# VectorE gets its own order of jobs within a step of a fused attention and feed-forward kernel

## The chip, the cores and the metric

The kernel runs on one core of a Trainium2 chip. The metric is the device time of one execution in microseconds (us). TensorE is called PE in the rows below, VectorE DVE, ScalarE ACT, GpSimd POOL, and SyncE, which issues most of the transfers, SP.

## The reference

One transformer layer on 8 batches of 128 tokens with 512 features, all in float32.

```
x = x + xattn(layernorm(x), ctx)        # 16 heads, dk = 8, 4 "superposed" components m
    q, k, v = proj(W) + interfere(...)  # y + 0.1 * amp * einsum('bhsdi,hij->bhsdj', y, interference)
    scores  = einsum('bhqdm,bhkdm->bhqkm', q, k) / sqrt(8);  softmax over k
    out     = einsum('bhqkm,bhkdm->bhqdm', weights, v) @ Wo.T + bo
x = x + ffn(layernorm(x))               # W_down( silu(W_gate x) * (W_up x) ), 1376 hidden units
```

## The kernel before

Each float32 operand of a large product is split in two parts: a high part, a copy rounded to a shorter format by ScalarE, and a low part, the difference, made by VectorE (`low`). A product is then three matmuls for each block of 128 of the contracted dimension: high by high, high by low, low by high (`product`, L887). "A low half" below is that difference of VectorE.

**Steps.** `plan()` writes down by hand at which step each job is done. Steps -2 and -1 prepare weights and batch 0. Steps 0 to 63 are the attention, 8 batches by 8 pairs of heads. In step g TensorE makes the raw scores of pair g (L952) for the row maxima, and the scores of pair g-5, with the maximum subtracted, for the exponential (L961). VectorE reduces the raw scores to maxima (L759, two passes, 1.28 us) at the head of each step; ScalarE takes the exponential (L590); TensorE multiplies weights and V (L984). The scores of step g+1 use the PSUM banks that the reduction of step g reads, so they wait for it. The small maxima of four heads are transposed ("shift"), copied by ScalarE and written by GpSimd's queue into `Qst` (L546).

**Jobs.** Behind the scores each step has a list of jobs `at[g]`, sorted by the tuple `WITHIN`, and each engine walks the same list and does its own part of each job:

- `proj`: a projection on TensorE, PSUM bank 5, evicted by VectorE with its bias into `kq` (L812); `stack`, one step later, transposes `kq` (L1046), and ScalarE and VectorE make the high and low part.
- `norm_out`: TensorE transposes the unnormalised outputs (L1055); VectorE takes the reciprocal of the sums (L832) and multiplies (L835) into `on`, in two pieces for each batch.
- `oT`, `xT`, `x2T`: TensorE transposes (L1059, L1041, L1063), ScalarE copies the high half, VectorE makes the low half (L715). `out`, or its first half `half_out`, multiplies `oT` with Wo.
- `ffw`: ScalarE makes the high part of a piece of feed-forward weights (L568), VectorE the low part (L720).
- `gate n`, `up n`: the products of the first five feed-forward blocks, n = 0 to 4, placed among the attention steps 55 to 74. ScalarE takes the tanh of the gate (L575); VectorE evicts the gate (L736) and the up product (L744); `h` and `hl` (one step after `up`) split the result.
- `norm`, `xn`, `resid`, `stats2`, `norm2`: layer norm and residual on VectorE.

All engines take their instructions in the order of the program and wait on counting semaphores: `dve_done` counts VectorE's evictions, and `DONE[job]` is the count that a waiter needs. PSUM banks 6 and 7 are handed in turn to the transposes (`BANK`), and a job of TensorE waits until VectorE or ScalarE has finished the job that had its bank before (`BEFORE`). Bank 5 holds projections, `out`, `gate 0`, `up 0`, `gate 1` and `up 1`.

Behind the steps, a loop over the other 17 feed-forward blocks has TensorE do `down(n - 5)` (L1079), gate n and up n. `down(0)` writes banks 4 to 7 in the order t = 0 to 3 and needs the last job in each: bank 6 had `oT` of batch 7, bank 7 had `x2T` of batch 7, which is the first VectorE job of step 75 before.

Of the kernel before, what the change touches and what calls it, by code (L numbers as in the profile page):

```python
# [39 lines left out]
def region_last(r):  # L40
# [7 lines left out]
                split_ctx=-5, cin=-4, half_k=-1, proj_k=0, stack_k=1, load_k=3, half_v=5, proj_v=6)  # L48
# [12 lines left out]
WITHIN = ("shift", "norm", "xn", "resid", "stats2", "norm2", "h", "split_ctx", "stack_load", "xin", "cin", "xres", "x1",  # L61
          "x2", "stack", "norm_out", "oT", "xT", "x2T", "hl", "ffw", "half", "proj", "half_out", "out",
          "half_gate", "half_up", "gate", "up")

GATE = ((55, 56), (61, 62), (67,), (70,), (72,))

# [89 lines left out]
def build(nc, x, ctxT, Wq, Wk, Wv, WoT, bq, bk, bv, bo, mix, amp, WgT, WuT, WdT, out):  # L156
    steps, at = plan()
# [27 lines left out]
    def freed(n, up):  # L185
# [6 lines left out]
    every = [j for g in steps for j in at.get(g, [])]  # L192
    by_act = lambda j: j[0] in ON_ACT or j[:2] == ("proj", VW) or j[0] == "bias" and j[1] != VW
    by_dve = lambda j: j == ("bias_out",) or j in JOB and j[0] not in ("shift", "biasT", "bias_dot", "norm_out") and (
        j[:2] != ("proj", VW) and (j[0] != "bias" or j[1] == VW))
    ACTED = {j: n + 1 for n, j in enumerate(j for j in every if by_act(j))}
    DONE = {j: n + 1 for n, j in enumerate(j for j in every if by_dve(j))}

    with ExitStack() as ctx:
        sem = lambda n: ctx.enter_context(nc.semaphore(n))  # L200
# [12 lines left out]
        stats2 = sb("stats2", [P, 6])  # L213
# [108 lines left out]
        nm_ready, rec_ready, on_ready, resid = sem("nm_ready"), sem("rec_ready"), sem("on_ready"), sem("resid")  # L322
# [19 lines left out]
        def ended(eng, *j):  # L342
# [5 lines left out]
            elif j[0] == "bias_dot":  # L348
                eng.wait_ge(dve_done, DONE[("bias_out",)])
            elif j in DONE:  # L350
                eng.wait_ge(dve_done, DONE[j])
            else:
                eng.wait_ge(act_done, ACTED[j])

# [24 lines left out]
        def _(sp):  # L379
# [42 lines left out]
            for g in steps:  # L422
                for j in at.get(g, []):
# [8 lines left out]
                    if j[0] == "stack":  # L432
                        w = j[1]
                        sp.wait_ge(act_done, ACTED[j])
                        if b >= 2:
# [71 lines left out]
        def _(pool):  # L507
# [16 lines left out]
            for g in steps:  # L524
                for j in at.get(g, []):
                    if j[0] == "norm":
                        power(j[1])
                    if j[0] == "Wo":
                        pool.wait_ge(act_done, ACTED[j])
                        pool.tensor_tensor(WL[3][:, :, :], Wn[3][:, :, :], WH[3][:, :, :].bitcast(F32), ALU.subtract  # L530
# [21 lines left out]
        def _(act):  # L552
# [28 lines left out]
            for g in steps:  # L581
# [16 lines left out]
                for j in at.get(g, []):  # L598
# [10 lines left out]
                    if j[0] == "W":  # L609
                        _, w, k = j  # L610
                        multiplied(act, *j)
                        high(turned(w, WH[w][:, k, :]), mixed_columns(w, ps))
# [48 lines left out]
                    if j[0] == "ffw":  # L661
                        _, m, k = j
                        if (m, k) == (0, 0):
                            multiplied(act, "proj", KW, B - 1)
                        if (m, k) == (0, 1):
                            multiplied(act, "proj", VW, B - 1)
                        if (m, k) == (1, 2):
                            act.wait_ge(b_ready, PAIRS * (B - 2))
                        if (m, k) == (3, 0):
                            act.wait_ge(b_ready, PAIRS * (B - 1))  # L670
                        if (m, k) == (4, 1):
                            act.wait_ge(v_ready, B * H)
                        if (m, k) == (5, 0):
                            multiplied(act, "out", B - 1)
                        split_weights_high(m, k)
# [15 lines left out]
        def _(dve):  # L691
# [20 lines left out]
            def low(j, dst, src, hi):  # L712

                dve.wait_ge(act_done, ACTED[j])
                return dve.tensor_tensor(dst, src, hi.bitcast(F32), ALU.subtract)  # L715
# [7 lines left out]
            def moments(rows, arrived, count, st, m, v, done, b):  # L723

                dve.wait_ge(arrived, count)
                dve.bn_stats(st[:, :], rows[:, :]).then_inc(done, 1)
                dve.wait_ge(done, 3 * b + 1)
                dve.bn_aggr(m[:, :], st[:, :]).then_inc(done, 1)
                dve.wait_ge(done, 3 * b + 2)
                dve.tensor_scalar(v[:, :], m[:, 1:2], EPS, None, ALU.add).then_inc(done, 1)  # L730
# [23 lines left out]
            for g in steps:  # L754
                if 0 <= g < B * PAIRS:
# [5 lines left out]
                    if i % 2:  # L761
# [3 lines left out]
                        if q:  # L765
# [2 lines left out]
                        dve.wait_ge(nm_ready, 2 * q + 1)  # L768
                        dve.tensor_tensor(nm[:, 1, :, :], mine, nm[:, 0, :, :].bitcast(F32), ALU.subtract
                                          ).then_inc(nm_ready, 1)  # L770
                for j in at.get(g, []):
                    b = j[-1]
                    n = JOB.get(j)
                    ps = None if n is None else PS[:, BANK[j], :]
# [74 lines left out]
                    if j[0] == "stats2":  # L849
                        moments(xres, dve_done, DONE[("out", b)], stats2, mv2, ve2, stat2, b)  # L850
                    if j[0] == "norm2":
# [29 lines left out]
        def _(pe):  # L881
# [88 lines left out]
            for g in steps:  # L970
# [18 lines left out]
                for j in at.get(g, []):  # L989
# [23 lines left out]
                    if j[0] == "W":  # L1013
                        _, w, k = j
                        pe.wait_ge(w_in[w] if w == VW else wkq_in[w][k], 16)
                        pe.wait_ge(mixed, 3)
                        for f in range(KB):
                            last = pe.matmul(ps[:, f * P:f * P + P], Wn[w][:, f, k * P:k * P + P], BD[:, f, :],
                                             start=True, stop=True)
# [110 lines left out]
```

## Time and profile before

| | |
|---|---|
| time, three runs | median 431.15 us (430.1, 431.15, 431.75) |
| the profiled execution | 432.98 us, of which the span from the first to the last instruction is 431.2 us |
| mean granted TensorE clock | 0.995 of full |
| busy share | PE 95%, PE weight loads 74%, DVE 60%, ACT 39%, POOL 13% |
| chain of work that ended last | PE 35% of the span, DVE 1% |
| DMA | 65.44 MB, mean 152 GB/s |

The times of rows are microseconds from the start of the span. A busy share says how much of the span an engine worked, and not whether anything waited for it; the idle times in brackets in the rows say that. In the forty slices of the page the VectorE is at 7 to 9 tenths up to the end of the attention, and at 2 tenths in the feed-forward stage behind it.

### The profile page before, as it was taken

Reading aid. Unit: us, or ns where it says so; the run is one execution under the profiler, and the core shown is the slowest. Engines: PE = TensorE matmul, PEld = TensorE weight load, DVE = VectorE, ACT = ScalarE, POOL = GpSimd, SP = SyncE. Lnnn points to the kernel's source line nnn. Section 1 sums busy time; section 2 is a strip of 40 time slices with the busy share of each in tenths; the row PEclk is TensorE's granted clock in tenths of the full one; section 3 lists DMA queues with packets and bytes.
Section 4 is the critical chain, followed back from the end, with each engine's and each line's share of the span. In section 5 each row is a group of like instructions: output and inputs, shape, how many; then the busy total and the mean of one; then the engine's idle time right before and its main releaser. Section 6 shows DMA issues by size and latency. Waiting matters only on the chain. (4 is left out here: it accounts for less than half of the span.)

```text
span 431.2 us, 9142 instructions
## 1 busy us (share of the span) xinstructions
PE 408.7 (95%) x3614; PEld 319.4 (74%) x3614; DVE 259.9 (60%) x515; ACT 170.3 (39%) x374; POOL 57.0 (13%) x97
## 2 busy tenths in 40 slices
PE   7978999999999999997998999999999999999996
PEld 7965676777777777675766778688878888888875
DVE  2753887888988888878788566744522224222212
ACT  1533246555655555464565654333311111111110
POOL 2402322221221231222122100000000000000000
PEclk9999999999999999999899999999999999999999
DMA  8976775766686576499543143494030005000002
GB/s 210 351 208 232 220 249 176 227 197 204 220 247 196 141 238 233 144 342 305 180 135 87 68 113 133 150 340 127 1 98 0 0 2 192 5 0 0 2 0 97
DMA packets 64370, 65.44 MB, mean 152 GB/s; under 512 B 7000, under 2 KB 50008, under 8 KB 62264
## 3 DMA queue, kind: packets, MB, share of 16 engines
q1 hardware_dynamic: 61176, 64.30, 46.5%
q0 software_dynamic: 2048, 0.54, 0.6%
q8 instruction: 29, 0.48, 0.5%
q10 hardware_dynamic: 1104, 0.02, 0.1%
q14 instruction: 13, 0.11, 0.1%
HBM read 43.20 MB, written 22.02 MB: 151 GB/s over the span
## 5 line engine op out<-in xcount | busy, mean ns | idle before, releaser
L590 ACT ACTIVATE PT<-PS 128x512 f32<-128x512 f32 x128 | 69.5, 595 | 72.5 <-PE PS L961 70.6
L759 DVE TENSOR_REDUCE mx<-PS 128x4 f32<-128x512 f32 x128 | 82.1, 683 | 22.7 <-PE PS L952 22.4
L546 POOL DMA_DIRECT2D Qst<-nmT x64 | 36.9, 580 | 154.0 <-ACT nmT L555 153.8
L952 PEld LDWEIGHTS PS<-Kst,Qst 24*128 24x128 f32 x512 | 33.6, 186 | 26.3 <-issue 21.3
L736 DVE SCALAR_TENSOR_TENSOR cin<-xin,PS 128x512 f32<-128x512 f32 (+1 forms) x22 | 15.1, 687 | 58.9 <-ACT xin L575 58.8
L952 PE MATMUL PS<-Kst,Qst 24*128 24x128 f32 x512 | 42.5, 284 | 2.9 <-DMA Qst<-nmT 1.6
L961 PE MATMUL PS<-Qst,Kst 26*128 26x128 f32 x512 | 42.5, 284 | 0.0
L575 ACT ACTIVATE xin<-PS 128x512 f32<-128x512 f32 (+1 forms) x22 | 13.2, 598 | 65.9 <-PE PS L887 63.9
L984 PE MATMUL PS<-PT,Vpad 128*32 128x128 f32 x1024 | 37.9, 277 | 0.4 <-ACT reg L597 0.4
L887 PE MATMUL PS<-x2H,gH 128*128 128x512 f32 (+1 forms) x88 | 35.1, 399 | 1.4 <-DVE kq L744 1.1
L961 PEld LDWEIGHTS PS<-Qst,Kst 26*128 26x128 f32 x512 | 33.5, 186 | 1.8 <-issue 1.8
L887 PE MATMUL PS<-x2H,uH 128*128 128x512 f32 (+1 forms) x88 | 34.9, 396 | 0.0
L887 PE MATMUL PS<-x2H,gL 128*128 128x512 f32 (+1 forms) x88 | 34.4, 391 | 0.0
L887 PE MATMUL PS<-x2H,uL 128*128 128x512 f32 (+1 forms) x88 | 34.4, 390 | 0.0
L887 PE MATMUL PS<-x2L,gH 128*128 128x512 f32 (+1 forms) x88 | 34.4, 390 | 0.0
L887 PE MATMUL PS<-x2L,uH 128*128 128x512 f32 (+1 forms) x88 | 34.3, 390 | 0.0
L744 DVE SCALAR_TENSOR_TENSOR kq<-cin,PS 128x512 f32<-128x512 f32 (+1 forms) x22 | 15.1, 686 | 25.6 <-PE PS L887 25.2
L887 PE MATMUL PS<-WH,cH 128*128 128x512 f32 x64 | 28.1, 438 | 1.2 <-DVE cL L715 1.2
L984 PEld LDWEIGHTS PS<-PT,Vpad 128*32 128x32 f32 x1024 | 25.0, 109 | 4.3 <-ACT reg L597 0.7
L887 PE MATMUL PS<-WH,cL 128*128 128x512 f32 x64 | 25.7, 402 | 0.0
L887 PE MATMUL PS<-WL,cH 128*128 128x512 f32 x64 | 25.6, 400 | 0.0
L887 PEld LDWEIGHTS PS<-x2H,gH 128*128 128x128 f32 (+1 forms) x88 | 16.3, 185 | 5.9 <-DVE kq L744 1.4
(125 smaller groups left out, 783.7 us busy)
## 6 DMA issues: line engine op xcount, KB each, us to landing
stack_scratch<-kqH SPq DMA_DIRECT2D x32, 256.0 KB, 2.9
Kst<-stack_scratch SPq DMA_DIRECT2D x8, 1024.0 KB, 5.5
Qst<-stack_scratch SPq DMA_DIRECT2D x8, 1024.0 KB, 5.0
stack_scratch<-kqL SPq DMA_DIRECT2D x16, 256.0 KB, 3.2
fin<-in_WgT_dram SPq DMA_DIRECT2D x10, 256.0 KB, 3.2
fin<-in_WuT_dram SPq DMA_DIRECT2D x10, 256.0 KB, 4.2
fin<-in_WdT_dram SPq DMA_DIRECT2D x10, 256.0 KB, 4.5
xin<-in_x_dram SPq DMA_DIRECT2D x8, 256.0 KB, 6.0
```

Source lines behind the costliest of these rows:

```text
L546: pool.dma_start(Qst[slot(j[1])][RROWS + p:P:SLOT, u, :, :].bitcast(F32), nmT[q % 2][4 * M * p:4 * M * (p + 1), :].bitcast(F32)).then_inc( ...
L575: act.activation(th[0:mj, :], PS[0:mj, GUBANK[n][0], :], ACT.Tanh, scale=0.5).then_inc(th_ready, 1)
L590: act.activation(PT[e % PTN][:, k, :, :], PS[:, 2 + k, :].rearrange("p (c t) -> p c t", c=4), ACT.Exp, scale=DK ** -0.5).then_inc(exp_read ...
L736: dve.scalar_tensor_tensor(out=hu[0:mj, :], in0=th[0:mj, :], scalar=1.0, in1=PS[0:mj, GUBANK[n][0], :], op0=ALU.add, op1=ALU.mult).then_in ...
L744: dve.scalar_tensor_tensor(out=hf[0:mj, :], in0=hu[0:mj, :], scalar=0.5, in1=PS[0:mj, GUBANK[n][1], :], op0=ALU.mult, op1=ALU.mult).then_i ...
L759: dve.tensor_reduce(mx[:, 2 * i + k, :], PS[:, k, :].rearrange("p (m t) -> p m t", m=M), AX.X, ALU.max, negate=True).then_inc(max_ready, 1)
L887: last = pe.matmul(out_, lhs(l, i), rhs(r, i), start=(i == k == 0), stop=(i == n - 1 and k == 2))
L952: last = pe.matmul(PS[:, h, m * S:m * S + S], Q[SLOT * q:SLOT * q + RROWS, u, m, :], K[SLOT * q:SLOT * q + RROWS, u, m, :], start=True, st ...
L961: last = pe.matmul(PS[:, 2 + h, m * S:m * S + S], K[SLOT * q:SLOT * q + SROWS, u, m, :], Q[SLOT * q:SLOT * q + SROWS, u, m, :], start=True ...
L984: last = pe.matmul(PS[32 * m:32 * m + 32, 4, 0:S], Vpad[b % 2][:, h, m, :], PT[v % PTN][:, h % 2, m, :], start=(h % PER == 0), stop=(h == ...
```

## The change

VectorE gets a sort order of its own, `VECTOR`, for the jobs of each step from 0 on. The other four engines keep `WITHIN`. `DONE` is counted in VectorE's new order. Nothing is added or taken away, and no instruction moves to another step or engine.

```
+VECTOR = ("norm", "xn", "resid", "stats2", "norm2", "split_ctx", "stack", "ffw", "proj", "up", "norm_out", "oT", "xT", "x2T",
+          "hl", "out", "gate")
...
+    dve_at = {g: sorted(at[g], key=lambda j: VECTOR.index(j[0]) if j[0] in VECTOR else len(VECTOR)) if g >= 0 else at[g]
+              for g in at}
...
-    DONE = {j: n + 1 for n, j in enumerate(j for j in every if by_dve(j))}
+    DONE = {j: n + 1 for n, j in enumerate(j for g in steps for j in dve_at.get(g, []) if by_dve(j))}
...
-                for j in at.get(g, []):
+                for j in dve_at.get(g, []):
```

Sorting the lists of `plan()` by both tuples shows the steps in which VectorE's order becomes another one:

| steps | order before | order after |
|---|---|---|
| 12 | norm_out, proj | proj, norm_out |
| 20, 28, 36, 44 | stats2, norm_out, proj | stats2, proj, norm_out |
| 16, 24, 32, 40, 48 | (xn), oT, proj | (xn), proj, oT |
| 55 | norm_out, x2T, ffw | ffw, norm_out, x2T |
| 56 | oT, ffw, gate | ffw, oT, gate |
| 60 | stats2, norm_out, ffw, up | stats2, ffw, up, norm_out |
| 64 | oT, up | up, oT |
| 65 | hl, ffw | ffw, hl |
| 68 | stats2, norm_out, ffw, up | stats2, ffw, up, norm_out |
| 71 | norm_out, x2T, ffw, up | ffw, up, norm_out, x2T |
| 72 | oT, hl, ffw, gate | ffw, oT, hl, gate |
| 75 | x2T, hl, three ffw | three ffw, x2T, hl |

## Rows read from the trace of the kernel before

**Rows 1.** Page, busy time and share of the span of each engine, instructions.
```profile
PE 408.7 (95%) x3614; PEld 319.4 (74%) x3614; DVE 259.9 (60%) x515; ACT 170.3 (39%) x374; POOL 57.0 (13%) x97
```

**Rows 2.** Chain of work that ended last, its first pieces: start, duration, what.
```profile
275.56 0.69 DVE x2L L715
276.25 0.60 DVE kqL L750
276.85 0.61 DVE gL L720
...
277.60 5.72 PE PS L887 x24
```

**Rows 3.** Waits: engine line <- releaser, us in total, times, longest.
```profile
PE PS L1046 <- DVE kq L812: 6.0, 13, 0.9
```

**Rows 4.** Timeline of PE and DVE, steps 20 to 22: start, duration, instruction, idle before.
```profile
101.87 0.40 PE L887 MATMUL PS<-WH,xTL 128*128 128x512 f32 x1
...
104.27 0.63 PE L1046 MATMUL PS<-ident,kq 128*128 128x128 f32 x4 [0.61 <-DVE kq L812]
...
102.48 0.46 DVE L832 RECIPROCAL rec<-PS 128x48 f32<-128x48 f32 x1
...
103.45 0.68 DVE L812 TENSOR_TENSOR kq<-PS,bias 128x512 f32<-128x512 f32 x1
...
106.93 0.69 DVE L759 TENSOR_REDUCE mx<-PS 128x4 f32<-128x512 f32 x1 [0.59 <-PE PS L952]
```

**Rows 5.** Timeline of DVE and PE, steps 16 and 17.
```profile
90.36 0.69 DVE L812 TENSOR_TENSOR kq<-PS,bias 128x512 f32<-128x512 f32 x1
...
91.58 0.48 PE L887 MATMUL PS<-WH,oTH 128*128 128x512 f32 x1
```

**Rows 6.** Timeline of ACT and PE, steps 55 to 57.
```profile
213.18 0.62 ACT L568 ACTIVATE uH<-fin 128x512 fp32r<-128x512 f32 x1
...
216.62 0.62 ACT L568 ACTIVATE dH<-fin 128x512 fp32r<-128x512 f32 x1
...
215.49 0.60 PE L1059 MATMUL PS<-ident,on 128*128 128x128 f32 x4
...
218.89 0.50 PE L887 MATMUL PS<-WH,oTH 128*128 128x512 f32 x1 [0.81 <-DVE cin L736]
```

**Rows 7.** Timeline of DVE and PE, steps 60 to 62.
```profile
231.52 1.28 DVE L759 TENSOR_REDUCE mx<-PS 128x4 f32<-128x512 f32 x2
...
231.66 0.50 PE L887 MATMUL PS<-x2H,gH 128*128 128x512 f32 x1 [1.12 <-DVE kq L744]
...
233.24 0.33 PE L952 MATMUL PS<-Kst,Qst 24*128 24x128 f32 x2
```

**Rows 8.** Timeline of DVE and PE, steps 64 and 65.
```profile
243.00 0.69 DVE L744 SCALAR_TENSOR_TENSOR kq<-cin,PS 128x512 f32<-128x512 f32 x1
...
243.75 0.50 PE L887 MATMUL PS<-WH,oTH 128*128 128x512 f32 x1 [0.24 <-DVE kq L744]
```

**Rows 9.** Timeline of DVE and PE, steps 71 and 72.
```profile
262.51 0.23 DVE L832 RECIPROCAL rec<-PS 128x12 f32<-128x12 f32 x1
...
263.38 0.68 DVE L715 TENSOR_TENSOR x2L<-PS,x2H 128x512 fp32r<-128x512 f32 x1
...
264.76 0.69 DVE L744 SCALAR_TENSOR_TENSOR kq<-cin,PS 128x512 f32<-128x512 f32 x1
...
264.50 0.60 PE L1059 MATMUL PS<-ident,on 128*128 128x128 f32 x4
```

**Rows 10.** Timeline of ACT and PE, step 75 and down(0).
```profile
275.43 0.62 ACT L568 ACTIVATE gH<-fin 128x512 fp32r<-128x512 f32 x1
...
276.43 0.40 PE L1079 MATMUL PS<-dH,xTH 128*128 128x512 f32 x1
```

**Rows 11.** Timeline of PE in step 53.
```profile
203.33 0.33 PE L952 MATMUL PS<-Kst,Qst 24*128 24x128 f32 x2 [1.59 <-DMA Qst<-nmT]
```

**Rows 12.** Window: us, PE, PEld, DVE, ACT, POOL busy, granted clock, DMA share, GB/s.
```profile
204.60:208.30 3.70, 3.70 (x30) 2.54 (x22) 1.94 (x5) 1.24 (x4) 0.00 (x0) 0.54 1.04 350
```

## The prediction

> **What bounds the kernel now.** I read the page first: TensorE is busy 408.7 of 431.2 us, VectorE 259.9 [rows 1]. The chain of work that ended last is TensorE alone from 277.60 us on, and its first links are three VectorE passes, the low half of the last `x2T`, a low half of the last early block, and a low half of weights [rows 2]. So time can be won or lost only where TensorE stands still, and the order of VectorE's passes matters only where one of them lets TensorE go on. The list of waits names the largest group of that kind in the attention: the transposes of `kq` wait for the eviction of the projection, 6.0 us in 13 places [rows 3]. Then I read the timelines of VectorE and TensorE side by side through every step in which the change gives another order (the nineteen in the table of the change), asking in each: what does TensorE wait for in the first instruction behind, and does that pass come earlier or later now? All positions below are those of the trace before; a delay of TensorE moves what follows it and is counted once.
>
> Two measures from the rows serve throughout. VectorE passes over 128x512 take 0.68 to 0.69 us, but two successive ones start about 0.60 apart, since each is recorded a little before the last has ended [rows 2]. From the end of such a pass to TensorE's start it is 0.14 us for transposes (103.45 + 0.68 to 104.27) [rows 4] and 0.06 us for a product (243.69 to 243.75) [rows 8].
>
> **The change, part by part.** No instruction is added; what counts is each release.
>
> *Steps 20, 28, 36, 44 (projection before normalising), a gain.* The last matmul of the projection starts at 101.87 and the passes ahead of it on VectorE end by 102.48, where the normalising starts; the eviction comes at 103.45, and TensorE, waiting for it, stands 0.61 us [rows 4]. With the eviction first it starts at 102.5, and the wait is gone. What can take it back: the next reduction on VectorE must be free earlier too. It stood 0.59 us idle waiting for TensorE's scores at 106.93 [rows 4], so it can give 0.59 and no more. The gain lies between 0 and 0.61; I take 0.6, since both rows say so. Four batches show this pattern, this being the first: -2.4 us.
>
> *Steps 16, 24, 32, 40, 48 (projection before the low half of `oT`), a small loss.* The eviction at 90.36 starts as soon as its product ends, also before the change, because the low half was made in the time ahead of it [rows 5]. Nothing is won. The low half now starts at 90.97, ends at 91.66, and the first half of `out`, which needs it and started at 91.58, goes to 91.72 [rows 5]. The reduction behind goes 0.6 us later, which the next step's spare time covers. 5 x 0.14 = +0.7 us. SyncE's store of the low half of K comes 0.6 us later as well, and the load of K behind it on that queue; it is placed at step 19 and first used at step 24. I cost that at nothing; without that cover it would be 0.6 us each.
>
> *Step 12.* The eviction could start only 0.1 us earlier, and TensorE did not wait there: 0. In step 68 the up product ends after all passes ahead of it, so it is evicted when it was; the normalising behind it has free time up to step 71: 0. Step 65 swaps two passes that nobody waits for: 0.
>
> *Steps 55 and 56 (weights before normalising), a loss.* The low half of `ffw 0,1` needs ScalarE's high half, which ends at 213.80, so VectorE now stands still at the head of the list until 213.84, with the normalising and the low half of `x2T 4` queued behind. Weights, normalising and low half then take 0.60 + 0.87 + 0.68 (0.87 from 262.51 to 263.38 [rows 9]) and end at 215.99. The transposes of `oT 5` need the bank of `x2T 4`: 216.13 in place of 215.49, 0.64 late [rows 6]. ScalarE's `dH` moves with them, from 217.24 to 217.88, and in step 56 VectorE again waits for it first; the low halves of weights and `oT` and the eviction of gate 0 then start at 217.92, 218.52 and 219.12, and the last ends at 219.81. TensorE's next product, which waited for that eviction already, goes from 218.89 to 219.87 [rows 6]: +1.0 us for both steps together.
>
> *Step 60 (up 0 before normalising), a gain that is mostly not kept.* The eviction comes 1.0 us earlier, and TensorE's wait of 1.12 us nearly vanishes. But VectorE makes the same passes before its reduction, which still ends at 231.52 + 1.28 = 232.80, and the next scores, at 233.24 before, can't pass 232.84 [rows 7]: -0.4 us.
>
> *Step 64 (up 1 before `oT 6`), a loss.* up 1 is evicted at 243.00 when its product is done, in both orders; the low half of `oT 6` had been made before it and now comes behind, 243.60 to 244.29, and the product with Wo that started at 243.75 needs it: 244.36 [rows 8]. +0.6 us.
>
> *Step 71 (weights and up 3 before normalising), the largest loss.* The eviction of up 3 waits for its product and starts at 264.76 whatever the order. The second piece of `norm_out 7` came in the time ahead of it, at 262.51; now it stands behind, 265.36, and ends 0.96 later at 266.32. TensorE's transposes of `oT 7`, which read it, started at 264.50, directly behind the product [rows 9]. They go to 266.45: +1.95 us, and everything behind them on TensorE's queue goes with them. In step 72 the weights' low half is first again and waits for ScalarE, but `oT 7` low and the product with Wo then meet within 0.1 us: 0.
>
> *Step 75 (three pieces of weights before `x2T 7`), a loss.* ScalarE's gH ends at 276.05, so the low halves start at 276.09, 276.69 and 277.29, and that of `x2T 7` at 277.90, ending at 278.58; before, it ended at 276.25 [rows 2, 10]. The fourth part of `down(0)` takes its bank: 276.43 before, 278.64 now, 2.2 us late [rows 10]. The gate product at 277.60 was held up itself by the low half of gL [rows 2], which now comes early; it follows the three matmuls at 0.23 each, at about 279.35. +1.75 us. From there the chain has no VectorE wait left to hide it [rows 2].
>
> **Sum.** -2.4 + 0.7 + 1.0 - 0.4 + 0.6 + 1.95 + 1.75 = +3.2 us on a span of 431.2, so 434.4, and 436.2 for an execution like the profiled one of 432.98. The median of the runs lies 1.8 below that one; on it the same sum gives 434.3. The bounds: without any of the first gain +5.6, with the last two losses halved +1.35.
>
> **Rivals.**
>
> *The clock falls behind a new stall.* In step 53 TensorE waits 1.59 us for a transfer [rows 11], and from 204.60 to 208.30 the granted clock is 0.54, that is mostly its lower level, 1.2 GHz; those 3.7 us do the work of 2.0, a cost of 1.7 [rows 12]. The stalls of 1.95 us at step 72 and 2.2 us at `down(0)` are longer than that wait. Against it: the work on both sides of the new stalls is dense, where step 53 had thin steps ahead. One more fall gives 436.0, two 437.7. The Trainium skill, TensorE: Matmul & The Clock Gate, in its section on HAM oscillation, gives waits for data of some 3 to 5 us as what brings the clock down in its example; by that neither new stall would do it, and the sum would stay; the row of a fall behind 1.59 us does not agree with it.
>
> *Not slower: the transfer of step 53 lands earlier.* The wait and the low clock behind it cost 1.6 + 1.7 = 3.3 us [rows 11, 12]. The weight loads of SyncE stand behind the store of the low half of K, which the change puts 0.6 us later in step 49, and so load the DMA engines a little later. If the small transfer gains by it all of its 1.6 us, the time is 434.3 - 3.3 = 431.0; from about 1 us on the change can't be told from none. For it: the DMA engines are full then (share 1.04) [rows 12]. Against: 0.6 us is less than the wait.
>
> *VectorE becomes the bound of steps 21 to 23.* The idle 0.59 us ahead of its reduction is spent to the last [rows 4]; if the passes hold the scores, the first gain is lost: 436.7.
>
> *The change does what it says and costs nothing at the end.* If the last two waits are covered by something that I don't see, 434.3 - 3.7 = 430.6.
>
> **How the numbers follow.** My forecast 0.50, its own range 433.2 to 435.2; the clock 0.15; the earlier transfer 0.15; VectorE as the bound 0.08; no cost at the end 0.07; the last together with the earlier transfer, 427.3, 0.05. A measurement of this kernel can tell about 0.5%, 2.2 us, from no change. Slower by more: 0.47 of my forecast, the clock, the bound, 0.70; within it 0.25; faster 0.05. The range reaches from the earlier transfer, 430.8, to one fall of the clock, 436.4.
>
> **What would show it.** After the change: no wait of 0.6 us ahead of L1046 in four batches; a wait of about 2 us of the transposes L1059 near 268 for `on`; one of about 2 us inside the first L1079 group for `x2L`; a wait for `oTL` of about 0.7 us at the half `out` behind up 1; the eviction of gate 0 about 1 us later. If L1059 does not wait there, or the product of up 3 ends much earlier than I think, the forecast is wrong.

## The result and the profile after

The changed kernel takes 436.06 us in the median of its first four runs (435.73 to 439.73), the kernel before 431.45 in four. The ratio is 1.0123, 95% interval 1.008 to 1.0166, that is 1.2% slower. The forecast was 434.3 us, 0.7% slower, with a range of its own from 433.2 to 435.2; the measured median lies above it, at the 436.0 that the prediction gave for one more fall of the clock. Run again beside 29 runs of the kernel before, the ratio is 1.0137 (1.0101 to 1.0172). Single runs spread by several us, so the means matter below: 436.99 us for the ten runs of the changed kernel, 431.43 for 98 runs of the kernel before that ran beside all experiments, 5.6 us apart. Differences of means below are to this 431.43, where no other kernel is named; ratios are to the runs on the same chip.

The profiled execution of the changed kernel is the slowest of its first four, 439.73 us with a span of 437.9. The lines of code named here are 5 higher than before (L812 is now L817). The page, busy time of each engine:

```profile
PE 412.9 (94%) x3614; PEld 321.7 (73%) x3614; DVE 259.3 (59%) x515; ACT 170.5 (39%) x374; POOL 57.4 (13%) x97
```

The same instructions [rows 1], and VectorE is no busier. The list of TensorE's waits: engine, line, releaser, us in total, times, longest.

```profile
PE PS L1051 <- DVE kq L817: 3.5, 9, 0.9
PE PS L957 <- DMA Qst<-nmT: 2.8, 1, 2.8
PE PS L1084 <- DVE x2L L720: 2.1, 1, 2.1
PE PS L1064 <- DVE on L840: 1.8, 1, 1.8
```

The group that the change aims at fell from 6.0 us in 13 places to 3.5 in 9 [rows 3], and two waits are new, for `x2L` and for `on`. Steps 20 and 21, where the change wins, in the timeline of VectorE and TensorE (start, duration):

```profile
102.43 0.68 DVE L817 TENSOR_TENSOR kq<-PS,bias 128x512 f32<-128x512 f32 x1
103.03 0.45 DVE L837 RECIPROCAL rec<-PS 128x48 f32<-128x48 f32 x1
...
103.55 0.66 PE L1051 MATMUL PS<-ident,kq 128*128 128x128 f32 x4
...
106.21 1.29 DVE L764 TENSOR_REDUCE mx<-PS 128x4 f32<-128x512 f32 x2
```

The eviction comes first, and the transposes have no idle time ahead of them. The reduction at 106.21 starts 0.72 us earlier than before and has none of the 0.59 us of idle time left that it had ahead of it [rows 4]. Steps 55 to 57:

```profile
213.97 0.69 DVE L725 TENSOR_TENSOR uL<-fin,uH 128x512 fp32r<-128x512 f32 x1 [1.04 <-ACT uH L573]
...
216.19 0.66 PE L1064 MATMUL PS<-ident,on 128*128 128x128 f32 x4 [0.31 <-DVE x2L L720]
...
218.04 0.69 DVE L725 TENSOR_TENSOR dL<-fin,dH 128x512 fp32r<-128x512 f32 x1 [0.70 <-ACT dH L573]
...
219.98 0.49 PE L892 MATMUL PS<-WH,oTH 128*128 128x512 f32 x1 [1.14 <-DVE cin L741]
```

VectorE stands still for ScalarE at the head of both steps with work queued behind, and both of TensorE's instructions come later for it [rows 6]. Step 60, step 64, steps 71 and 72:

```profile
231.79 0.50 PE L892 MATMUL PS<-x2H,gH 128*128 128x512 f32 x1 [0.16 <-DVE kq L749]
...
233.94 0.33 PE L957 MATMUL PS<-Kst,Qst 24*128 24x128 f32 x2 [0.49 <-DVE mx L764]
...
244.30 0.68 DVE L720 TENSOR_TENSOR oTL<-PS,oTH 128x512 fp32r<-128x512 f32 x1
...
245.09 0.47 PE L892 MATMUL PS<-WH,oTH 128*128 128x512 f32 x1 [0.89 <-DVE kq L749]
...
266.04 0.69 DVE L749 SCALAR_TENSOR_TENSOR kq<-cin,PS 128x512 f32<-128x512 f32 x1 [0.98 <-PE PS L892]
266.64 0.23 DVE L837 RECIPROCAL rec<-PS 128x12 f32<-128x12 f32 x1
...
267.75 0.63 PE L1064 MATMUL PS<-ident,on 128*128 128x128 f32 x4 [1.81 <-DVE on L840]
```

The wait behind up 0 fell from 1.12 to 0.16 us, and 0.49 us of it came back as a wait of the scores for the reduction [rows 7]. The list puts the wait of 0.89 us down to `kq`, but `kq` was done at 244.39; the pass that ends at 244.98, just ahead of the product, is `oTL` [rows 8]. In step 71 VectorE is idle 0.98 us ahead of up 3 while the normalising that TensorE needs stands behind it [rows 9]. Step 75 and `down(0)`:

```profile
281.30 0.68 DVE L720 TENSOR_TENSOR x2L<-PS,x2H 128x512 fp32r<-128x512 f32 x1
...
282.04 0.50 PE L1084 MATMUL PS<-dH,xTH 128*128 128x512 f32 x1 [2.06 <-DVE x2L L720]
...
282.84 0.40 PE L892 MATMUL PS<-x2H,gH 128*128 128x512 f32 x1
...
283.32 0.63 PE L892 MATMUL PS<-x2H,gL 128*128 128x512 f32 x1
283.75 0.63 PE L892 MATMUL PS<-x2H,gH 128*128 128x512 f32 x1
```

The last two rows are the surprise: from 283.32 us on, 1.3 us after TensorE resumed, each matmul takes 0.63 us in place of 0.40. Three windows (length in us, TensorE busy and its instructions, granted clock, DMA share, GB/s) show the lower of the clock's two levels there and behind step 53, and the higher one in between:

```profile
202.30:208.00 5.70, 5.56 (x50) 0.50 0.82 279
208.00:283.30 75.30, 67.44 (x688) 1.00 0.33 99
283.30:285.10 1.80, 1.80 (x6) 0.50 0.95 269
```

Setting the start of the same instruction of TensorE in both traces against each other gives where the 6.8 us of these two executions lie (the first scores start 0.37 us earlier in the changed kernel, from the loads at the start):

| stretch | difference grows from, to | measured | in my sum |
|---|---|---|---|
| steps 12 to 49 | -0.37 to -2.05 | -1.7 (four gains of 0.7, five losses of 0.17, small rest) | -1.7 |
| step 53, wait and low clock | -2.05 to +0.14 | +2.2 | 0 |
| steps 55 to 57 | +0.14 to +1.09 | +0.95 | +1.0 |
| step 60 | +1.09 to +0.70 | -0.4 | -0.4 |
| step 64 | +0.70 to +1.29 | +0.6 | +0.6 |
| steps 71, 72 | +1.29 to +3.25 | +1.95 | +1.95 |
| steps 73, 74 | +3.25 to +3.41 | +0.15 | 0 |
| step 75, to the gate product | +3.41 to +5.24 | +1.85 | +1.75 |
| behind it, low clock | +5.24 to +6.78 | +1.5 | 0 |

Each stretch that VectorE's order sets came out within 0.15 us, the first one because its two terms miss in opposite directions. What is missing is the clock, and a transfer wait that varies. The 2.2 us at step 53 belong to this pair of executions, 1.2 us of them to the longer wait (2.8 for 1.6): the same comparison between e1 and e12 below, a second execution of each kernel, gives 0.1 us there and 4.5 us in all.

### The profile page after: what moved, and what is told of

It is laid out like the page before. It is cut to its first block and busy times, and to the rows that moved or that the text cites. A ratio compares the mean times of both kernels' runs of the same rounds, so it can differ in the third digit from the quotient of the medians.

```text
span 437.9 us, 9142 instructions
## 1 busy us (share of the span) xinstructions
PE 412.9 (94%) x3614; PEld 321.7 (73%) x3614; DVE 259.3 (59%) x515; ACT 170.5 (39%) x374; POOL 57.4 (13%) x97
```

## The experiments

Where a kernel keeps the old order in some steps, only the condition in `dve_at` is changed:

```
-              ... if g >= 0 else at[g]
+              ... if g >= 0 and g not in (71, 75) else at[g]     # e4; the others likewise
```

**e1, the changed kernel again.**

> The changed kernel once more, unaltered, as the control on this chip. Theory A (the releases in the sum of the prediction plus a second stretch at the lower clock behind the stall of the last x2T): the median stands 4.5 to 5.5 us above the kernel before, and the trace again shows a clock near 0.5 for 1.5 to 3.5 us behind the L1084 wait. Theory B (the second low stretch and the longer transfer wait of step 53, 2.76 us, were accidents of the one profiled execution): 3.2 us above, mean clock at 0.995, and the transfer wait back near 1.6 us.

Median 437.56 us, ratio 1.0137, 5.9 us above the kernel before on its chip, a little over the 4.5 to 5.5 of theory A. Of its ten runs in all not one has a mean clock above 0.994; of 98 runs of the kernel before 48 have 0.998 or more. The waits for x2L and on are 2.0 and 1.8 us again, the transfer wait is 1.8, and the low stretch behind `down(0)` is there. The clock is that of theory A; the transfer wait is back near 1.6, as theory B had it.

**e2, the new order below step 52 only.**

> VectorE's new order in steps below 52 only, the old one from 52 on. By the sum of the prediction this part alone is worth 4 x -0.6 + 5 x 0.14 = -1.7 us. Theory A (the new order in step 48 makes the transfer wait and the low clock of step 53 longer by 2.2 us in all): the gain is eaten there, +0.5 us against before. Theory B (they are independent of the order): -1.7 us. Every wait of the stretch behind 260 us is as in the kernel before.

Ratio 0.9975 (0.9946 to 1.0004), mean 430.43, -1.0 us, between the two theories and not clear of no change. The transfer wait is 2.4 us in its trace, and the gain of 1.7 us ahead of step 53 is gone behind it. Three of twelve runs have a clock of 0.998 or more; their mean, 427.9, is 2.5 us under the 430.47 of such runs before. So it looks as if the passes are won and part of it goes to step 53; three runs are few for that.

**e3, steps 20, 28, 36 and 44 only.**

> The new order in the four steps 20, 28, 36 and 44 alone (projection evicted before the outputs are normalised). The wait of 0.6 us of L1051 goes in each of them, and nothing else in the order differs. Sum: -2.5 us. Theory A (step 48's order lengthens the transfer wait of step 53): that wait stays at 1.6 us here, total -2.5 us. Theory B (its length depends on how the transfers meet, not on step 48): anything from -2.5 to -0.3 us, with the wait between 1 and 3 us.

Median 428.73 us, ratio 0.9948 (0.9917 to 0.9979), mean -2.3 us. The transfer wait is 2.5 us though step 48 has its old order, in the list of TensorE's waits of e3:

```profile
PE PS L957 <- DMA Qst<-nmT: 2.5, 1, 2.5
```

Theory A for the wait falls, and with it my thought that the later store of K's low half is needed for a long wait. In the seven traces that share all orders and loads up to step 54 (after, e1, e2, e4 to e7) it reads 2.8, 1.8, 2.4, 2.5, 1.7, 1.6 and 1.2 us.

**e4, e5, e6, which late stall costs what.**

> The changed kernel with the old order in steps 71 and 75 only. The stalls of 1.81 us (transposes of oT for on) and 2.06 us (down(0) for x2L) go. Theory A (these two cost 1.95 + 1.75 us, and the clock fall behind the second one 1.6 us more): 5.3 us below the changed kernel, level with the kernel before within 0.7 us. Theory B (the clock falls anyway, because it falls behind the end of the attention): 3.7 us below the changed kernel, 1.5 us above before.

> The changed kernel with the old order in step 71 only: the stall of 1.81 us for on goes, that of 2.06 us for x2L stays. Theory A (the second stretch at the lower clock is set off by the stall at down(0) alone): the low clock behind down(0) stays, and the time falls by 1.95 us against the changed kernel. Theory B (it takes both stalls, 15 us apart): no low clock near 280 us, and the time falls by about 3.7 us.

> The changed kernel with the old order in step 75 only: the stall of 2.06 us at down(0) goes, that of 1.81 us for on stays, with dense products on both sides. Theory A (the stall at down(0), with the short wait and the transposes ahead of it, is what brings the clock down): no low clock behind 260 us in any stretch, the time falls by 1.75 + 1.75 = 3.5 us against the changed kernel. Theory B (any stall near 2 us does it in some runs): a low stretch behind 268 us in the trace, or mean clocks below 0.994 in some runs, and a fall by less than 3 us.

| | late stalls left | ratio (interval) | low clock in 260 to 290 us |
|---|---|---|---|
| e1 | on, x2L | 1.0137 (1.0101 to 1.0172) | yes |
| e5, old order in 71 | x2L | 1.0077 (1.005 to 1.0104) | no |
| e6, old order in 75 | on | 1.005 (1.0029 to 1.007) | no |
| e4, old order in both | none | 1.004 (1.0014 to 1.0065) | no |

The window from 260 to 290 us (length, TensorE busy, granted clock, DMA share, GB/s) in e1:

```profile
260.00:290.00 30.00, 25.59 (x107) 0.94 0.54 179
```

The same window in e5:

```profile
260.00:290.00 30.00, 26.63 (x119) 1.00 0.58 189
```

The same window in e6:

```profile
260.00:290.00 30.00, 27.31 (x125) 1.00 0.52 176
```

The same window in e4:

```profile
260.00:290.00 30.00, 28.37 (x130) 1.00 0.55 183
```

With both stalls the clock falls, in three traces of three (after, e1, e9); in the one trace of e5 and the one of e6, with one stall each, it holds. That fits theory B of e5, but it does not show that it takes the pair. The low clock does not begin at a fixed distance from the stall: it comes 1.2, 0.5 and 0.2 us after TensorE resumes in after, e1 and e9. And taking the first stall away also moves the second one, which ends at 277.16 us in e5 and at 278.34 in e1. So the moment at which a stall falls may decide as well, and no run here holds it fixed.

The means lie 2.9 us (e5), 3.7 us (e6) and 3.9 us (e4) under the changed kernel's. For e6 theory A said 3.5. For e5 theory B said 3.7. For e4 theory A said 5.3 with the clock up and theory B 3.7 with the clock down: the clock is that of A, the time that of B. One thing was new in the list of TensorE's waits of e5:

```profile
PE PS L1084 <- DVE x2L L720: 2.1, 1, 2.1
PE PS L892 <- DVE oTL L720: 0.7, 1, 0.7
```

The order of step 72, which I had costed at 0, costs 0.7 us as soon as step 71 doesn't make TensorE late anyway. It hid behind the larger stall, and it makes up for most of what e5 lacks, and for half of what e4 lacks. e4's trace has a granted clock of 0.86 from 190 to 215 us, where the kernel before has 0.93 in both of its traces, so the rest may lie in step 53.

**e7, the stall at down(0) filled.**

```
+                        if t == 3:
+                            pe.wait_ge(hf_ready, LEAD)
+                            for _ in range(9):
+                                pe.transpose(PS[:, 1, 0:S], ident[:, :], ident[:, :])
```

> The changed kernel, with 9 transposes of the identity (written to a free bank and never read) put ahead of the wait for x2L in down(0), so that TensorE works through most of the stall of 2.06 us. The stall's length as such stays. Theory A (the idle time there brings the clock down): no low stretch near 280 us, the time falls by 1.7 us against the changed kernel although TensorE does more. Theory B (the clock falls for another reason): the low stretch stays and the time is that of the changed kernel within 0.5 us.

Bank 1 is free there, which the added wait on `hf_ready` makes sure of. The ratio falls from 1.0137 to 1.0087 (1.0056 to 1.0119), and the clock holds, as the window of e7 shows:

```profile
260.00:290.00 30.00, 26.55 (x123) 1.00 0.55 180
```

The pass that TensorE waits for still ends the idle time that is left, in the list of its waits in e7:

```profile
PE PS L1088 <- DVE x2L L720: 1.1, 1, 1.1
```

TensorE does nine instructions more and the kernel is faster: theory A. The intervals of e1 and e7 overlap, so the one trace carries this more than the times.

**e8, e9, e11, later loads.** In the kernel before, the changed one, and the one of e10:

```
-LOADS = (49, 52, 57, ...     X2_LOADS = (45, 45, 45, 50)
+LOADS = (49, 54, 57, ...     X2_LOADS = (45, 45, 45, 52)
```

> The kernel before, with two groups of transfers ahead of step 53 placed later: the load of x2 of batch 3 at step 52 in place of 50, and the load of feed-forward weights 1 at step 54 in place of 52. Theory A (the small transfer to Qst waits because the DMA engines are full, and the low clock of step 53 follows from that wait): the wait of 1.6 to 2.8 us shrinks below 1 us, the clock stays at 1.00 in most runs, and the time falls by 1.5 to 3 us, to 428.5 to 430. Theory B (the wait is the latency of GpSimd's small transfer itself): wait, clock and time unchanged.

> The changed kernel with the later loads of the run before_fewer_loads (x2 of batch 3 at step 52, feed-forward weights 1 at step 54). Theory A (the low clock of step 53 in nearly all runs of the changed kernel comes from the transfer wait of 1.2 to 2.8 us there): the wait is gone from the trace, runs at a mean clock of 0.995 or more appear where the changed kernel had 0.982 to 0.994, and the time falls by 1.5 to 3 us, to 1.0% or less over the kernel before. Theory B (the low clock depends on something else that the new order brings): the clocks stay as they are and the time with them.

> The same five steps together with the later loads. Theory A (the transfer wait brings the low clock): 1 to 2 us below the run with the five steps alone, 426.5 to 428 us, with the clock at 1.0 in most runs. Theory B: no difference from the five steps alone.

e8: 431.15 us, ratio 1.0004 (0.9984 to 1.0025). The wait is absent from its trace and the clock is 1.00, and 8 of its 12 runs have a clock of 0.998 or more, but the time is what it was. e9: ratio 1.0118 with a wait of 2.1 us and mean clocks of 0.987 to 0.992, no better. e11: 428.17 us, ratio 0.9921 (0.9887 to 0.9955), beside 0.9937 for e10; not told apart, though 7 of its 12 runs have a clock of 0.998 or more, where e10 has 2. The wait in its trace is 2.0 us. So the wait stays with the later loads in two traces of three; what sets it stays open.

**e10, the new order in steps 20, 28, 36, 44 and 60.**

> The new order only where TensorE waits for the pass that it brings forward, steps 20, 28, 36, 44 and 60. By the trace of the changed kernel this is worth 4 x 0.65 + 0.39 = 3.0 us, no stall is added. Theory A: 0.7% under the kernel before. Theory B (the low clock of step 53 becomes more frequent in every kernel that reaches it with the new order, as in the runs with the order new below step 52): the half of it is lost again, 0.3 to 0.5% under.

428.1 us, ratio 0.9937 (0.9904 to 0.9971), mean 428.93: 2.5 us faster than before, of 3.0 that the passes are worth. Only two of its twelve runs have a clock of 0.998 or more. That is theory A for the time, within its interval, and theory B for the clock.

**e12, the kernel before again, with a trace.**

> The kernel before once more, unaltered, for a second trace. Theory A (the transfer wait of step 53 and the low clock behind it come and go from run to run): a wait other than 1.59 us, and a clock of 1.0 or 0.995. The start of the first scores is at 41.9 us or about 1.8 us earlier, as in the runs of the changed kernel. Theory B: the same rows as in the first trace.

431.69 us, a transfer wait of 1.7 us and a low stretch behind it, both nearly as in the first trace. The first scores start at 40.2 us, not 41.9. The other traces divide in the same way, at 40.0 to 40.2 or 41.5 to 41.9 us; it is part of the spread of the times.

**e13, e14, e15, step 53 filled as well.** Ahead of the scores of steps 52 and 53:

```
+                if g in (52, 53):
+                    ended(pe, "out", 4)
+                    for _ in range(10):
+                        pe.transpose(PS[:, 5, 0:S], ident[:, :], ident[:, :])
```

> The kernel before with 10 transposes of the identity ahead of the scores of steps 52 and 53, written to bank 5 and never read, which fill part of the waits there (0.66 and 1.2 to 2.8 us). Theory A (TensorE's idle time there brings the low clock): no low stretch in the trace, the mean clock at 0.998 or more in all runs where it was so in about half, and the mean time 1 us lower. Theory B: clocks as before, time 0 to 1 us higher by the added work.

> The changed kernel with both fills, the one of steps 52 and 53 and the 9 transposes ahead of the wait for x2L. Theory A (what the changed kernel costs over the sum of my prediction is the low clock): no low stretch, and the time 3.2 us over the kernel before's mean at clock 1.0 of about 430.2, that is 433.4 in the mean, with the two waits for on and x2L still there. Theory B (a cost without idle time or clock is missing in the sum): 434.5 or more at a clock of 0.998 or more.

> The new order in steps 20, 28, 36, 44 and 60 alone, with the fill of steps 52 and 53. Theory A: the clock at 0.998 or more in all runs and a mean of 427.5 us, 1.4 us below the same kernel without the fill (428.9). Theory B: no gain from the fill.

The added `ended` waits until the job before has left bank 5. e13: all twelve runs at a clock of 1.0, where half of the runs of the unfilled kernel are lower. The window around step 53 in e13:

```profile
190.00:215.00 25.00, 24.62 (x354) 1.00 0.81 261
```

The time is the same, ratio 0.9995 (0.9973 to 1.0017): the 20 transposes cost about what the clock gives back. Their mean, 431.12 us, is 0.65 us above the 430.47 of the unfilled kernel's runs at such a clock. e14 tests the whole account. Its windows around steps 53 and 75:

```profile
190.00:215.00 25.00, 23.09 (x331) 1.00 0.74 232
260.00:290.00 30.00, 26.55 (x124) 1.00 0.59 192
```

Both of VectorE's late passes are still there in the list of TensorE's waits of e14:

```profile
PE PS L1068 <- DVE on L840: 1.8, 1, 1.8
PE PS L1092 <- DVE x2L L720: 1.1, 1, 1.1
```

Ten of its twelve runs have a mean clock of 1.0, and these take 433.83 us in the mean, 3.4 us over the 430.47 of the kernel before at such a clock. Beside e13, which has the same fill of step 53, it is 2.7 us, and the two traces, whose first scores both start at 40.1 us, differ by 3.3 us at the end. My sum was 3.2. Theory A said 433.4 and theory B 434.5 or more; the mean lies between, nearer to A. The other two runs are at 0.994, so the fills do not keep the clock up in every execution. The overall ratio is 1.0067 (1.0044 to 1.0089), against 1.0123 and 1.0137 for the changed kernel without the fills. e15: 427.42 us, ratio 0.9914 (0.9882 to 0.9946), all runs at 0.999 or more. It has the lowest median here, 0.9% under before and about 2% under the changed one; its interval overlaps those of e10 and e11.

## Why the prediction was right or wrong

It had the direction and the waits of VectorE's order, and the amount too small: the mean difference is 5.6 us against 3.2.

- *Projection before normalising, -2.4.* Right in kind. All four waits are gone, and each is worth 0.7 us in the traces (0.66 to 0.72), 2.8 in all, where the prediction held that VectorE could give 0.59 and no more [rows 4]. e3, with these four steps alone, gives -2.3 us in the mean. The rival "VectorE becomes the bound of steps 21 to 23" did not come about; its 436.7 us is near the measured time, but the four gains that it takes away are there in the trace.
- *The five low halves of oT, +0.7.* A little low: five times 0.17, 0.85 us. This miss, 0.2 us of small differences elsewhere and the miss above mostly cancel; that the stretch up to step 49 came out at exactly -1.7 is luck.
- *Steps 55 and 56, +1.0; step 60, -0.4; step 64, +0.6.* Right within 0.1 us each, by the trace.
- *Step 71, +1.95, and step 75, +1.75.* Right: 1.95 and 1.85. e5 and e6 take the two waits away one by one. The cost of 0 for step 72 was right only in company: alone it is 0.7.
- *The step that failed is the rival "the clock falls behind a new stall", which I gave 0.15 and left out of the sum.* It holds the difference, together with the transfer wait of step 53. The changed kernel's stalls, which end at 267.75 and 282.04, are followed by a stretch at the lower level in each of three traces, with 1.5 us lost in the profiled execution. In step 53 there is a low stretch in all eight traces of kernels with the whole new order up to step 54 and no fill there (after, e1, e2, e4 to e7, e9); but both traces of the kernel before have one too, and half of its runs a mean clock below 0.998. With the idle time filled at both places (e14) the cost is 2.7 to 3.4 us, and the sum of 3.2 lies in that. So 2.7 to 3.4 us of the 5.6 are VectorE's waits, and the other 2.2 to 2.9 us go away with the fills, which hide the transfer wait as well as the idle time. The mean granted clock says that most of this is the clock: it is 0.990 in the ten runs of the changed kernel and 0.997 in the 98 of the kernel before, and 0.007 of 434 us is an estimate of 3 us, an upper one, since TensorE stood still in a part of the low stretches. The price that I gave the rival, 1.7 us a fall, was about right; its chance was too small.
- The wide range of the prediction ends at 430.8 and 436.4, where its own rivals give 431.0 and 436.0; nothing hangs on that, as the measured 436.06 lies outside the forecast's own range and at the upper end of the wide one.
- *My argument against that rival*, that the work on both sides of the new stalls is dense, did not hold: with the two stalls 14 us apart the clock fell in all three traces. With one alone it held (e5, e6), in one trace each. Here the Trainium skill, TensorE: Matmul & The Clock Gate, section HAM oscillation, has waits of some 3 to 5 us in its example of a clock that falls; the rows here show a fall behind waits of 1.81 and 2.06 us, and the measurement decides.
- *The rival "the transfer of step 53 lands earlier"* went the other way in the profiled execution, 2.8 us for 1.6 [rows 11]. e3 shows that the order of step 48 is not needed for it.
- *The rival "it costs nothing at the end"* is excluded by the trace: both waits are there, 1.81 and 2.06 us.

Not settled: what sets the length of the transfer wait of step 53; whether the second fall of the clock takes both stalls or depends on when a stall comes; and whether the new order makes the low clock of step 53 more frequent. e2 has 9 of 12 runs below 0.998 and the kernel before 50 of 98, which chance could give. But all 30 runs of e4, e5 and e6, which have e2's order up to step 54, are below 0.998, so in some of them the later steps of the new order may cost clock too; their single traces show a low stretch in step 53 alone.

## What to carry to other kernels

An eviction moved forward in an in-order queue wins only where its product is already done; where it has to wait for the product or for ScalarE's half, everything that was done in that time is now late. So for each pass look at the idle time ahead of it, and move a job only in the steps where a row shows TensorE waiting for it: five steps of nineteen gave 0.6% less time, all nineteen 1.2% more. Where a new order adds waits near 2 us for TensorE, price the lower clock as well, and try whether giving it something to do there is worth its own cost.

## What the runs showed of the hardware that I had not expected

The granted clock fell to its lower level behind waits of about 2 us: after 1.81 and 2.06 us, 14 us apart with TensorE mostly busy between them, in three traces of three, while it held in the one trace with each alone. Transposes whose result nobody reads kept the clock at 1.00 through the same stall in the trace of e7, and through step 53 in twelve runs of twelve (e13). And one kernel's executions differ by 1.7 us in when the first scores start, 40.2 or 41.9 us in two traces of the kernel before, which is more than half of what VectorE's waits cost in this change.
